# Token tiles of 128 that cross image borders, with the residual and the per-token factors re-tiled by DMA

### Which function is being tuned?

```python
h = patchify(x) @ W.T + b                                  # (32, 49, 256)
x1 = layernorm(h)
pos_ret = (cos(p) * cumsum(cos(p) * (x1 @ Wpv + bpv)) + sin(p) * cumsum(sin(p) * (...))) / 16
key = tanh(x1 @ Wk + bk) * pi
gate = sigmoid(gelu(concat(x1, shift(x1)) @ Wg1 + bg1) @ Wg2 + bg2)
kv_ret = (cos(key) * cumsum(shift(cos(key)) * kv * gate) + sin(key) * cumsum(...)) / (sqrt(max(cumsum(gate), 1)) * 16)
bw = softmax(gelu(x1 @ Wb1 + bb1) @ Wb2 + bb2)
z = layernorm(bw[0] * pos_ret + bw[1] * kv_ret) * ln_g + ln_b
h = h + x1 + z @ Wo + bo
x2 = rmsnorm(layernorm(h));  u = gelu(x2 @ ternary(w_up).T)  # 1024 hidden features
out = h + rmsnorm(u) @ ternary(w_down).T
```

### What does the change do?

The 1568 tokens are cut into 12 tiles of 128 and one of 32, which cross the borders of images and groups. Groups 0 to 2 have three tiles (384 tokens), group 3 has three and the tile of 32 (416 tokens). The retrieved memories of up to 24 tokens left over by a group are carried to the next by a small ScalarE copy, one for each of the two memories. The residual and three factors of each token are still made on tiles of 98 tokens; DMAs on SyncE's queue move them to the tiles of 128. A piece ends at each border of either tiling. Buffers get new places, the bias is added to all four residuals by GpSimd (to two before), the PSUM banks are handed out anew, and the order of calls is rewritten on all engines, from the embedding on. The core of the diff:

```diff
+    NW = TG // 128
+    REM = TG - NW * 128
+    NR = G * REM
+    LEAD = (G - 1) * REM
+    TW = [NW * 128 + (g == G - 1) * NR for g in range(G)]
+    NTW = [NW + (g == G - 1) for g in range(G)]
+    NTILE = sum(NTW)
...
-        ghl = arena[:, 8 * n:8 * n + FC * TG].bitcast(F16).rearrange("p (f s t) -> p f s t", f=FC, s=2)
+        ghl = arena[:, 8 * n:8 * n + FC * TW[-1]].bitcast(F16).rearrange("p (f s t) -> p f s t", f=FC, s=2)
+        pos_ret = arena[:, 8 * n + FC * TW[-1]:8 * n + (FC + DH) * TW[-1]].rearrange("p (h t) -> p h t", h=DH)
...
+        res_w = [dn_f[:, 0:NW * D], dn_f[:, NW * D:2 * NW * D], tokw_f[:, 0:NW * D], aw_f[:, 7 * D:11 * D]]
+        z_T = [up_f[:, i * NW * D:(i * NW + NTW[2 + i]) * D] for i in range(2)]
...
+        def rows(t):
+            return 128 if t < NW else NR
+
+        def wide_order(g, q):
+            last = range(NW, NTW[g])
+            return [0, 1, 2, *last] if q == 0 else [0, 1, *last, 2]
+
...
+        def pieces(g):
+            cuts = sorted({g * TG + t * TT for t in range(NT + 1)}
+                          | {t * 128 for t in range(NTILE) if g * TG < t * 128 < (g + 1) * TG})
+            return [(a % TG // TT, a % TG % TT, a // 128, a % 128, e - a) for a, e in zip(cuts, cuts[1:])]
...
-        BIASED_BY_POOL = (0, 1,)
...
+        BIASED_BY_POOL = (0, 1, 2, 3)
...
+            def move_residual(g):
+                if g in BIASED_BY_POOL:
+                    sp.wait_ge(res_biased, BIASED_BY_POOL.index(g) + 1)
+                else:
+                    sp.wait_ge(res_done, g + 1)
+                sp.wait_ge(tern_done, 2)
+                sp.wait_ge(aw_done, 4)
+                for t, row, n, at, size in pieces(g):
+                    w = min(n // NW, G - 1)
+                    sp.dma_start(res_w[w][at:at + size, (n - w * NW) * D:(n - w * NW + 1) * D],
+                                 res[g][row:row + size, t * D:(t + 1) * D]).then_inc(res_moved[g], 16)
+
+            def move_factors(g):
+                sp.wait_ge(kvw_done, g + 1)
+                sp.wait_ge(denom2_done, g + 1)
+                for t, row, n, at, size in pieces(g):
+                    sp.dma_start(zmv[at:at + size, n, 2:5], factors[row:row + size, g, t, 2:5]).then_inc(factors_moved[g], 16)
...
+            move_residual(0)
+            move_residual(1)
+            move_residual(2)
+            move_factors(0)
+            move_factors(1)
+            move_factors(2)
+            move_factors(3)
+            store(0, 0)
+            store(0, 1)
+            move_residual(3)
+            store(1, 0)
+            store(1, 1)
+            store(2, 0)
+            store(2, 1)
+            store(3, 0)
+            store(3, 1)
...
                 pool.wait_ge(pos_multiplied, 2 * g + 2)
-                nc.gpsimd.tensor_tensor(m_pc, m_pc, m_ps, ALU.add).then_inc(pos_ret_done, 1)
+                if g > 0:
+                    pool.wait_ge(pos_carried, g)
+                nc.gpsimd.tensor_tensor(pos_ret[:, :, LEAD:], m_pc.rearrange("p (h t) -> p h t", h=DH),
+                                        m_ps.rearrange("p (h t) -> p h t", h=DH), ALU.add).then_inc(pos_ret_done, 1)
...
             def scale_pos(g):
                 act.wait_ge(posT_in_psum, g + 1)
-                act.wait_ge(expo_done, g + 1)
+                act.wait_ge(factors_moved[g], 16 * len(pieces(g)))
                 if g >= 2:
                     act.wait_ge(zF_in_psum, g - 1)
                     act.wait_ge(zmv_done, g - 1)
                 else:
                     act.wait_ge(tern_done, 1)
-                for t in range(NT):
-                    ins = nc.scalar.activation(z_T[g % 2][:, t * D:(t + 1) * D], tiles(POS_AT[g])[:, t, :], ACT.Copy,
-                                               scale=expo[:, g, 0, t:t + 1])
+                for t in range(NTW[g]):
+                    ins = nc.scalar.activation(z_T[g % 2][0:rows(t), t * D:(t + 1) * D], wide(POS_AT[g])[0:rows(t), t, :],
+                                               ACT.Copy, scale=zmv[0:rows(t), NW * g + t, 2:3])
                 ins.then_inc(pos_scaled, 1)
...
+            def kv_carry(g):
+                act.wait_ge(kv_ret_done, g)
+                act.wait_ge(kvT_in_psum, g)
+                nc.scalar.activation(kv_ret[:, :, 0:LEAD], kv_ret[:, :, TG:TG + LEAD], ACT.Copy).then_inc(kv_carried, 1)
...
             def blend(g):
-                dve.wait_ge(kvw_done, g + 1)
+                dve.wait_ge(factors_moved[g], 16 * len(pieces(g)))
                 dve.wait_ge(kvT_in_psum, g + 1)
                 dve.wait_ge(pos_scaled, g + 1)
-                for t in range(NT):
-                    r = z_T[g % 2][:, t * D:(t + 1) * D]
-                    ins = nc.vector.scalar_tensor_tensor(out=r, in0=tiles(KVT_AT[g])[:, t, :], scalar=kvw[:, g, t:t + 1],
-                                                         in1=r, op0=ALU.mult, op1=ALU.add)
+                for t in range(NTW[g]):
+                    r = z_T[g % 2][0:rows(t), t * D:(t + 1) * D]
+                    ins = nc.vector.scalar_tensor_tensor(out=r, in0=wide(KVT_AT[g])[0:rows(t), t, :],
+                                                         scalar=zmv[0:rows(t), NW * g + t, 4:5], in1=r, op0=ALU.mult,
+                                                         op1=ALU.add)
                 ins.then_inc(blend_done, 1)
...
             def second_residual(g):
...
+                dve.wait_ge(res_moved[g], 16 * len(pieces(g)))
...
+            def wide_T(src, g, dst):
+                for t in range(NTW[g]):
+                    for m in range(DH):
+                        ins = nc.tensor.transpose(wide(dst)[0:rows(t), t, m * 128:(m + 1) * 128], src(m, t), ident[:, :])
+                return ins
...
             def pos_to_T(g):
                 pe.wait_ge(pos_ret_done, g + 1)
-                to_T(lambda m, t: m_pc[:, m * TG + t * TT:m * TG + (t + 1) * TT], POS_AT[g]).then_inc(posT_in_psum, 1)
+                wide_T(lambda m, t: pos_ret[:, m, LEAD - g * REM + t * 128:LEAD - g * REM + t * 128 + rows(t)],
+                       g, POS_AT[g]).then_inc(posT_in_psum, 1)
...
             def attention_out(g):
                 pe.wait_ge(z_rest, g + 1)
                 pe.wait_ge(aw_done, 4)
-                for t in range(NT):
+                for t in range(NTW[g]):
                     n = 0
                     for k in range(DH):
                         for v, w in ((z_h, aw_h), (z_l, aw_h), (z_h, aw_l)):
-                            ins = mm(tiles(WO_AT[g])[:, t, :], v[:, k, t * TT:(t + 1) * TT], slot(w, WO, k), start=(n == 0),
-                                     stop=(n == 3 * DH - 1))
+                            ins = mm(wide(WO_AT[g])[0:rows(t), t, :], v[g][:, k, t * 128:t * 128 + rows(t)], slot(w, WO, k),
+                                     start=(n == 0), stop=(n == 3 * DH - 1))
                             n += 1
                 ins.then_inc(wo_in_psum, 1)
...
             def ffn_up(g, q):
                 pe.wait_ge(x2_rest, g + 1)
...
                     i = 0
                     for k in range(DH):
                         for v in (x2_h[g], x2_l[g]):
-                            ins = mm(UP_AT[g][q][:, f % 2, 0:TG], upT[:, k, f * 128:(f + 1) * 128], v[:, k, :], start=(i == 0),
+                            ins = mm(UP_AT[g][q][:, f % 2, 0:TW[g]], upT[:, k, f * 128:(f + 1) * 128], v[:, k, :], start=(i == 0),
                                      stop=(i == 2 * DH - 1))
...
             def gram(g, chunks):
                 pe.wait_ge(g_rest, NQ * g + chunks[-1] + 1)
                 for q in chunks:
-                    for t in range(NT):
-                        o = GRAM_AT[g][0:TT, t // 2, (t % 2) * 2 * TT:(t % 2 + 1) * 2 * TT].rearrange("p (a t) -> p a t", a=2)
+                    for t in wide_order(g, q):
+                        n = rows(t)
+                        o = GRAM_AT[g][0:n, t // 2, t % 2 * 256:t % 2 * 256 + 2 * n].rearrange("p (a t) -> p a t", a=2)
                         for f in (2 * q, 2 * q + 1):
-                            ins = mm(o, ghl[:, f, 0, t * TT:(t + 1) * TT], ghl[:, f, :, t * TT:(t + 1) * TT],
-                                     start=(f == 0 and t % 2 == 0), stop=(f == FC - 1 and t % 2 == 1))
+                            v = ghl[:, f, :, t * 128:t * 128 + n]
+                            ins = mm(o, v[:, 0, :], v, start=(f == 0 and t % 2 == 0), stop=(f == FC - 1 and t in (1, 2)))
                     ins.then_inc(gram_read, 1)
 
             def ffn_down(g, q):
                 pe.wait_ge(g_rest, NQ * g + q + 1)
                 pe.wait_ge(ternT_done, 4)
-                for t in range(NT):
+                for t in wide_order(g, q):
+                    n = rows(t)
                     for f in (2 * q, 2 * q + 1):
                         for a in range(2):
-                            ins = mm(tiles(DOWN_AT[g])[:, t, :], ghl[:, f, a, t * TT:(t + 1) * TT], dnT[:, f, :],
```

(182 more changed lines are left out.)

572 lines of the change are left out of this document (266 added, 306 removed).

### Where does the old version spend its time?

The page is one execution under the profiler, slowest core; times in us unless marked ns, Lnnn a source line. Parts: engine busy times, 40 slices in busy tenths (PEclk is TensorE's granted clock), DMA queues, the critical chain, the costliest instruction groups (busy, mean ns, idle before and its releaser), DMA issues.

```text
span 205.4 us, 3841 instructions
## 1 busy us (share of the span) xinstructions
PE 191.1 (93%) x1411; PEld 141.8 (69%) x1411; DVE 165.3 (80%) x397; ACT 136.1 (66%) x216; POOL 112.9 (55%) x79
## 2 busy tenths in 40 slices
PE   7897998799999989999999999899999999999990
PEld 2565566456556765666577558499888996997990
DVE  4367948887797899869999799999998999636533
ACT  0586999851659987993769799845966346915600
POOL 4002448659009896999969975857597331201010
PEclk9999999699999999999999999999999999999999
DMA  6999999970000000000000000000020002001102
GB/s 213 282 268 271 311 387 226 218 144 3 0 3 0 0 0 3 0 0 5 0 0 2 3 2 0 0 3 2 3 78 0 3 9 72 0 0 51 31 2 78
DMA packets 15835, 13.72 MB, mean 67 GB/s; under 512 B 10133, under 2 KB 14633, under 8 KB 15817
## 3 DMA queue, kind: packets, MB, share of 16 engines
q1 hardware_dynamic: 15520, 13.42, 24.6%
q10 hardware_dynamic: 296, 0.06, 0.2%
HBM read 9.47 MB, written 1.61 MB: 54 GB/s over the span
## 4 chain that ended last, share of the span: by engine, by line
PE 69%; DMA 9%; ACT 8%; DVE 5%; SPq 3%; issue 3%; POOL 1%; DVEq 0%; ACTq 0%
PE pair L1461 16%; PE pair L1590 14%; PE pair L1404 10%; PE pair L1569 8%; DMA arena<-in_x_dram 6%; PE pair L1580 5%; PE pair L1553 4%; PE pair L1415 4%; PE pair L1421 3%; DMA x_l<-arena 3%; SPq L401 3%; PE pair L1503 2%; DVE arena L1099 2%; DVE arena L1061 1%; ACT ring_T L631 1%
## 5 line engine op out<-in xcount | busy, mean ns | idle before, releaser
L1099 DVE TENSOR_TENSOR_SCAN arena<-inside,arena 128x784 f32<-128x784 f32 x16 | 33.1, 2083 | 0.0
L1461 PE MATMUL pair<-x_h,aw_h 128*128 128x392 f16 x88 | 29.3, 333 | 0.7 <-ACT x_l L721 0.7
L1590 PE MATMUL pair<-dnT,arena 128*98 128x256 f16 x256 | 29.8, 273 | 0.0
L1461 PE MATMUL pair<-x_h,aw_l 128*128 128x392 f16 x88 | 29.3, 332 | 0.0
L1461 PE MATMUL pair<-x_l,aw_h 128*128 128x392 f16 x88 | 29.2, 332 | 0.0
L1590 PEld LDWEIGHTS pair<-dnT,arena 128*98 128x98 f16 x256 | 28.0, 124 | 0.6
L1404 PE MATMUL pair<-x_h,tokw_hl 128*128 128x392 f16 x96 | 26.4, 343 | 2.0 <-DMA x_l<-arena 2.0
L487 POOL TENSOR_TENSOR arena<-arena,table 128x784 f32<-128x784 f32 x8 | 18.9, 2367 | 15.6 <-DVE arena L1099 15.6
L1569 PE MATMUL pair<-x_h,upT 128*128 128x392 f16 x64 | 21.1, 329 | 0.7 <-DVE kvg L1088 0.6
L1569 PE MATMUL pair<-x_l,upT 128*128 128x392 f16 x64 | 21.1, 329 | 0.0
L769 ACT ACTIVATE pair<-pair 128x784 f32<-128x784 f32 x16 | 13.0, 815 | 11.0 <-PE pair L1569 11.0
(11 more groups left out here) (194 smaller groups left out, 476.7 us busy)
## 6 DMA issues: line engine op xcount, KB each, us to landing
arena<-in_x_dram SPq DMA_DIRECT2D x6, 784.0 KB, 7.5
out_dram<-aw_f SPq DMA_DIRECT2D x8, 196.0 KB
up_f<-in_L_ffn_w_up_dram SPq DMA_DIRECT2D x1, 1024.0 KB, 10.1
dn_f<-in_L_ffn_w_down_dram SPq DMA_DIRECT2D x1, 1024.0 KB, 12.1
tokw_f<-in_L_tok_W_dram SPq DMA_DIRECT2D x1, 768.0 KB, 4.4
aw_f<-in_L_attn_Wg_dram SPq DMA_DIRECT2D x1, 512.0 KB, 7.8
aw_f<-in_L_attn_Wpv_dram SPq DMA_DIRECT2D x1, 256.0 KB, 7.2
aw_f<-in_L_attn_Wk_dram SPq DMA_DIRECT2D x1, 256.0 KB, 8.0
```

The source lines that it names most:

```text
L1099: nc.vector.tensor_tensor_scan(m, inside[:, :], u, 0.0, ALU.mult, ALU.add).then_inc(done, 1)
L1461: ins = mm(images(o), w[:, at:at + 128], v, start=(n == 0), stop=(n == total - 1))
L1590: ins = mm(tiles(DOWN_AT[g])[:, t, :], ghl[:, f, a, t * TT:(t + 1) * TT], dnT[:, f, :], start=(f == 0 and a == 0 and t % 2 == 0), stop=(f ...
```

### What were the times without the change?

| | before |
|---|---|
| median of 3 runs | 206.39 us (206.05 to 207.77) |
| the profiled execution | 207.13 us, span 205.4 us |
| TensorE busy | 191.1 us (93%), 1411 matmuls |
| VectorE busy | 165.3 us (80%) |
| ScalarE busy | 136.1 us (66%) |
| GpSimd busy | 112.9 us (55%) |
| chain that ended last | TensorE 69%, DMA 9%, ScalarE 8%, VectorE 5% |
| down projection, Gram, Wo matmuls | 256 (29.8 us), 128 (11.6 us), 96 |

### What happened to the run time?

New time over old: 1.0648, so slower.

| | before | after |
|---|---|---|
| median time | 206.22 us (205.91 to 207.77, 4 runs) | 222.47 us (219.87 to 225.45, 4 runs) |
| profiled execution, span | 207.13 us, 205.4 us | 219.96 us, 218.2 us |
| TensorE busy, idle in the span | 191.1 us, 14.3 us | 194.7 us, 23.5 us |
| mean granted clock | 0.991 | 0.945 |
| VectorE, ScalarE busy | 165.3 us, 136.1 us | 160.6 us, 132.6 us |

The change makes the kernel slower: the ratio is 1.0648, 95% interval 1.0557 to 1.0739. Disturbed runs are in the medians and not in the ratio, which is why the medians lie further apart.

A forecast was written before the change was run, and what follows sets the result against it. TensorE was taken as the bound from 130 to 205 us, busy for 70.2 of 75 us. Savings of 8.7 us less 2.5 us given back leave 6.2 us: 206.4 becomes 200.2 us, range 196.5 to 204.5 us.

The forecast's parts named there:

- The step that failed: Between softmax and blend: factor copies delay blends by a few us, partly filled by other groups' matmuls, giving back 2.5 us.
- the prediction's own row of SyncE: SyncE's queue: 0.59 us on each issue, so seven pieces hold up each group's blend by 4.1 us.
- the stated way to the other side: Seven issues delay each blend 4.1 us, TensorE fills a quarter: about 210 us; slower by over 1% had chance 0.08.
- The saving: On TensorE: fewer matmuls of unchanged duration save 8.7 us in sum, nearly all on the path.
- the down projection: On TensorE: 256 matmuls become 208; 48 fewer save 5.4 us.
- the Wo projection: On TensorE: 96 matmuls become 78, which saves 2.0 us.
- the transposes of the memories: On TensorE: the two sets go from 64 to 52, which saves 1.3 us.
- They give nothing: On TensorE: Gram, hidden layer and transposes back stream as many columns as before, so no saving.
- The tail after the last hidden layer: End of the kernel: group 3 keeps four tiles, so the tail stays as long as before.
- VectorE has room: From 130 to 205 us: VectorE, busy for 58.0 of 75 us, is not the bound.
- had long to go: Residual copies, as many as the 28 factor copies, have long to go; no cost in us was given.
- VectorE and ScalarE did lose work: Groups 0 to 2 lose their fourth tile, the blend alone 0.4 us a group, mostly off the path.

### Why was the prediction wrong?

The prediction was 200.2 us, 6 us less than before, for 78 TensorE matmuls fewer; measured were 222.47 us, a ratio of 1.0648. It gave slower by over 1% a chance of 0.08.

**The main cause** is the seven small copies of per-token factors that each group needs between the softmax and the scaling of its retrieved memories. SyncE's queue issues them one behind another, at a median of 0.74 us each, and the scaling starts 6 to 8 us after the last factor is written. ScalarE sits idle ahead of the scaling for 12.4 us in sum, and as its order is fixed, so does TensorE: its idle time rises from 14.3 to 23.5 us. With these copies left out the changed kernel took 207.81 us, ratio 0.9974; with one copy a group in their place 208.85 us, ratio 1.0044; with the copies alone put into the kernel before, nothing else changed, 219.75 us, ratio 1.0549. Taken out of the changed kernel they are worth 14 us by the ratios, and 11.1 us by the traces from VectorE's first key-value scan on (139.7 us to the end in place of 150.8), as the trace without them was 2.6 us ahead before any of them was issued. Put into the old kernel they cost 11 us.

**The step that failed** is "I expect the factor copies to delay blends by a few microseconds that other groups' matmuls fill in part, and give back 2.5 us". They took 11 to 14 us, and where they were waited for, nothing was won back: in the kernel before with the copies alone, ScalarE's waits of 5.0 and 5.5 us in groups 1 and 3 made the kernel later by 4.9 and 5.5 us, and groups 0 and 2, whose scaling came late anyway, lost nothing. The delay itself was in the prediction's own row of SyncE: seven issues at 0.59 us, 4.1 us. That was the stated way to the other side, and it is what happened, but even that sum gave only 210 us. It priced the issues alone, without the time from the last issue to the data's arrival (1.7 us in group 3), and each issue took 0.74 us and not the 0.59 us read from an input load. It let TensorE alone wait, while the copies stop ScalarE and all that stands behind the scaling in its order. And it left out the clock.

**The clock was left out.** The prediction multiplied durations at the full clock. In the changed kernel the granted clock falls to 0.5 (1.2 GHz) behind the stalls: at 90 to 92 us after 3.0 us without a matmul, again behind a stall of 3.7 us that ends at 125.5 us, and its mean is 0.945 where it was 0.991. As an estimate, the part of the clock that was held back is worth 12.0 us of the span (0.055 x 218.2) in place of 1.8 us, idle time at half the clock included. This is how TensorE can be busy for 194.7 us with 114 matmuls fewer, where it was 191.1 us. The Trainium skill, page "TensorE: Matmul & The Clock Gate", section "Part 1: The HAM clock gate (the "warmup" mystery)", says that the array's clock depends on how busy TensorE has been of late; the stalls here and the falls behind them agree.

**The saving was mis-sized.** The prediction had 8.7 us: 48, 18 and 12 matmuls fewer at 0.109 us or more. The counts are right, and so are durations in groups 0 to 2. But group 3 takes 416 tokens with a tile of 32 rows, and there the down projection's 64 matmuls take 7.84 us where 64 took 7.0 us. So the down projection saves 4.5 us (144 x 0.109 + 7.84 = 23.5 us in place of 256 x 0.1095 = 28.0 us), the Wo projection 1.8 us and the transposes of the memories 1.3 us. "They give nothing" was wrong of the rest: the Gram matmuls of group 3 take 3.7 us where they took 2.7 us, and each of its two sets of transposes back 1.15 us where it took 0.68 us; together that costs 2.0 us. The net is about 5.6 us. Why a group with a tile of 32 rows takes longer for each matmul was not looked into. The tail after the last hidden layer did not stay as long either: its 96 matmuls of down projection and Gram take 11.5 us where they took 9.7 us.

**The saving also did not reach the end.** Without the factor copies the span is 204.5 us, 0.9 us less than before: less work of some 5.6 us, against idle time of 15.8 us for 14.3 and a mean clock of 0.964 for 0.991, which is 5.5 us by the same estimate; the three agree with the measured span to some 2 us and no better. The prediction took the change for one of tile sizes and passed over the rewritten order. In it TensorE waits at 66 to 74 us, ahead of any factor copy, for a ScalarE copy (2.3 us) and for VectorE, which has a long scan in front (2.0 us without the factor copies). Two swaps of order there, on VectorE and ScalarE, took the kernel without factor copies from a ratio of 0.9974 to 0.986. Filling the wait with dummy matmuls in place of the swaps lifted the clock of 68 to 90 us from 0.79 to 1.00. It changed the ratio by nothing that can be told (0.9969), and VectorE was busy for 21.8 of those 22 us. The traces, taken from the GpSimd product ahead of VectorE's first key-value scan to the end, tell them apart: 141.5 us with neither, 139.4 us with the dummies, 137.6 us with the swaps. So the half clock was part of the cost, and the order of the calls cost more than the clock alone gives back. "VectorE has room" had been read from the sum of 130 to 205 us, and does not hold here; even in the sum it hid that VectorE was busy for 28.8 of the 30 us from 130 to 160. What keeps the best variant, 0.986, from the 0.973 that 5.6 us of 206 would give was not looked into.

**What held.** The residual copies "had long to go" and cost little: without them the changed kernel took 217.79 us, some 2 us less, with intervals that overlap (1.0381 to 1.0688 and 1.0557 to 1.0739). The one cost to be seen is that the third group's residual copies stood in SyncE's queue until 81.3 us with the first factors ready at 79.8 us. VectorE and ScalarE did lose work (4.7 and 3.5 us busy).

### What carries over to other kernels?

Count the DMAs between a producer and its consumer, not their bytes: on one queue seven copies of 12 bytes a row put 6 to 8 us into a path where one put at most 3, and ask for each group whether its schedule has that time. If the engine that waits also feeds another in a fixed order, price the wait on both, and add the time that TensorE then works at half the clock. A saving that comes from fuller tiles goes by the sum over all tiles, the ragged last one too, and counts only in the stretches where that engine is the bound.

### What did the runs show of the hardware?

- The 28 copies of factors took 0.547 to 0.852 us each on SyncE's queue (median 0.737), and in the kernel before, with nothing around them changed, 0.554 to 0.956 (median 0.736). With one copy a group, the scaling of groups 1 and 3 started 2.3 and 3.0 us after the last factor, so one copy took no longer than that. The Trainium skill, page "DMA: Bandwidth & Descriptors", section "Anatomy of one DMA — SWDGE (gpsimd) path", puts the fixed cost of a DMA at about 2 us and says that completion latency dominates it and not setup. It states this of DMAs issued by GpSimd; the bounds from one copy a group on SyncE's queue agree in size. For seven in a row the issues outweigh the completion: six issues of the third group took 4.7 us, and 2.0 us passed from the end of the sixth to the start of the scaling, the seventh in it.
- A VectorE scan of 128 x 784 took 4.25 us at 67.39 us, with GpSimd at work on SBUF from 67.3 to 70.0 us. In the kernel with the two swaps, two such scans from 70.82 us took 1.76 and 1.78 us. The second ran beside a GpSimd product of 128 x 784 that started behind it, at 72.68 us, and it was that one that took long, 3.11 us where it took 1.71 us at 71.73 us in the changed kernel. This was seen and not tested by itself.
